# Moving the one-token layer's steps in the last local layer of a decoder, and narrowing its scores to 33 keys

### What does this kernel compute?

```python
for i in range(DEPTH):                 # DEPTH = 6, HEADS = 16, DIM_HEAD = 64, WINDOW = 32
    x = attn_layer(shift_tokens(x), Wqkv[i], q_scale[i], k_scale[i], Wo[i]) + x
    x = ffn_layer(shift_tokens(x), ln_g[i], ln_b[i], W1[i], b1[i], W2[i], b2[i]) + x
# attn_layer: q, k, v of 16 heads, q and k normalised and rotated; a token attends to itself
# and the 32 tokens before it (33 keys); softmax; weighted values; product with Wo
# ffn_layer: layer norm, (a, gate) = xn @ W1 + b1, (a * gelu(gate)) @ W2 + b2
# shift_tokens: half of the channels come from the token before
```

### What was edited?

Score matmuls of the lone token go over 33 columns instead of 128 and stand in slot 8, ahead of the fifth projection; softmax follows in slots 8 and 9. In slot 10 the first two heads of group 11 are turned ahead of the sixth projection, and the lone token's probabilities are turned behind it. The products with the values and with Wo move into group 11's slots 1 and 2, and write to PS[1] instead of OB.

```diff
--- before.py
+++ after.py
@@ -1212,30 +1212,33 @@
             for step in E_POST:
                 chain_pe(pe, 0, step)
 
-            def row_step(slot, layer):
-                if slot == 3:
+
+            def row_step(name, layer):
+                if name == "scores":
                     pe.wait_ge(f_on, rank(ROW) * UNITS // 2)
                     pe.wait_ge(r_q, 1)
                     for c in range(CH):
                         k0 = c * 416 + P + WIN
-                        last = nc.tensor.matmul(OB[0:NH, 0:P], RQ3[:, c, :], QKT[:, k0:k0 + P], start=(c == 0), stop=(c == CH - 1))
+                        last = nc.tensor.matmul(OB[0:NH, P - 1 - WIN:P], RQ3[:, c, :], QKT[:, k0 + P - 1 - WIN:k0 + P],
+                                                start=(c == 0), stop=(c == CH - 1))
                     last.then_inc(r_s, 1)
-                elif slot == 4:
+                elif name == "turn":
                     pe.wait_ge(r_p, 1)
                     nc.tensor.transpose(OB[:, P:2 * P], RPR, ident).then_inc(r_t, 1)
-                elif slot == 5:
+                elif name == "weigh":
                     pe.wait_ge(r_pt, 1)
+                    pe.wait_ge(f_t1, len(NORMED) * 2 * DEPTH)
                     for h in range(NH):
                         r = h % 2
-                        last = nc.tensor.matmul(OB[DH * r:DH * r + DH, 256 + h // 2:257 + h // 2], VF4[:, layer % 2, h, 0:DH], RPT[:, h:h + 1],
+                        last = nc.tensor.matmul(PS[1][DH * r:DH * r + DH, h // 2:h // 2 + 1], VF4[:, layer % 2, h, 0:DH], RPT[:, h:h + 1],
                                                 start=True, stop=True)
                     last.then_inc(r_o, 1)
-                elif slot == 6:
+                elif name == "wo":
                     fturn(pe, 0, layer, "wo")
                     pe.wait_ge(r_ot, 1)
                     pe.wait_ge(ld_fo[layer % 2], 16 * (layer // 2 + 1))
                     for c in range(CH):
-                        last = nc.tensor.matmul(OB[:, 272:273], WF[layer % 2][1][:, c, :], ROUT[:, c:c + 1], start=(c == 0), stop=(c == CH - 1))
+                        last = nc.tensor.matmul(PS[1][:, 16:17], WF[layer % 2][1][:, c, :], ROUT[:, c:c + 1], start=(c == 0), stop=(c == CH - 1))
                     last.then_inc(tile[0], 1)
 
             def core(g, p, layer, slot, amid):
@@ -1260,9 +1263,12 @@
                 if slot == AHEAD and g + 1 < 2 * DEPTH:
                     heads_of(g + 1, 1 - p, 0)
                     heads_of(g + 1, 1 - p, 1)
+                    if g == ROW:
+
+                        project(1, layer, 5)
+                        row_step("turn", layer)
                 if g == ROW:
                     amid()
-                    row_step(slot, layer)
                     return
                 if slot < UNITS and slot % 2 == 0:
 
@@ -1308,7 +1314,7 @@
                     if u % 2 == 0 and n:
                         pe.wait_ge(f_on, rank(g) * UNITS // 2 + k)
                     if u == 0 and g == ROW + 1:
-                        pe.wait_ge(tile[0], at(layer, "woe") + 1)
+                        pe.wait_ge(r_pt, 1)
                     for j in range(2):
                         c = (2 * j + r) * (DH + 1)
                         terms = [(j, layer % 2)] if p == 0 else [(2 * j, layer % 2), (2 * j + 1, 2)]
@@ -1316,6 +1322,8 @@
                             last = nc.tensor.matmul(OB[:, c:c + DH + 1], PTF4[:, n % 2, i, :], VF4[:, buf, 4 * k + 2 * j + r, :],
                                                     start=(i == terms[0][0]), stop=(i == terms[-1][0]))
                     last.then_inc(f_o, 1)
+                if g == ROW + 1 and slot in (1, 2):
+                    row_step(("weigh", "wo")[slot - 1], layer)
 
             def tail_step(name, q, layer):
                 fo, f1, f2 = WF[layer % 2][1:]
@@ -1378,9 +1386,11 @@
                   (5, AFTER): (0, 1), (6, AFTER): (2,), (7, AFTER): (3,), (8, AMID): (4,), (8, AFTER): (5,)}
 
             def side(slot, place, tail, proj):
+                if (slot, place, proj) == (8, BEFORE, (1, DEPTH - 1)):
+                    row_step("scores", DEPTH - 1)
                 for name in PE.get((slot, place), ()):
                     if isinstance(name, int):
-                        if proj and proj[1] < DEPTH:
+                        if proj and proj[1] < DEPTH and (name, proj) != (5, (1, DEPTH - 1)):
                             project(*proj, name)
                     elif tail and tail != (0, DEPTH - 1):
                         tail_step(name, *tail)
@@ -1536,9 +1546,11 @@
                 if slot == AHEAD and g + 1 < 2 * DEPTH:
                     heads_of(g + 1, 1 - p, 0)
                     heads_of(g + 1, 1 - p, 1)
+                    if g == ROW:
+                        project(1, layer, 5)
                 if g == ROW:
                     amid()
-                    if slot == 3:
+                    if slot == 9:
                         act.wait_ge(r_mx, 1)
                         nc.scalar.activation(RPR[0:NH, P - 1 - WIN:P], OB[0:NH, P - 1 - WIN:P], ACT.Exp, bias=RST[0:NH, 0:1], scale=1.0,
                                              accum_out=RST[0:NH, 1:2]).then_inc(r_e, 1)
@@ -1627,7 +1639,7 @@
                     project(1, DEPTH - 1, "nr")
                 for name in SIDE.get((slot, place), ()):
                     if isinstance(name, int) or name == "nr":
-                        if proj and proj[1] < DEPTH and (slot, name, proj) != (9, "nr", (1, DEPTH - 1)):
+                        if proj and proj[1] < DEPTH and (proj != (1, DEPTH - 1) or slot < 9):
                             project(*proj, name)
                     elif tail and tail != (0, DEPTH - 1):
                         tail_step(name, *tail)
@@ -1867,24 +1879,15 @@
                             last = nc.vector.tensor_copy(RQ[rows, r::NH + 2].unsqueeze(2), QKT[rows, 0:CH * 416].rearrange("p (c k) -> p c k", c=CH)[:, :, P - 1:P])
                         last.then_inc(r_q, 1)
                     amid()
-                    if slot == 3:
+                    if slot == 8:
                         dve.wait_ge(r_s, 1)
                         nc.vector.tensor_reduce(RST[0:NH, 0:1], OB[0:NH, P - 1 - WIN:P], AXX, ALU.max, negate=True).then_inc(r_mx, 1)
+                    elif slot == 9:
                         dve.wait_ge(r_e, 1)
                         nc.vector.reciprocal(RST[0:NH, 2:3], RST[0:NH, 1:2]).then_inc(r_rc, 1)
                         dve.wait_ge(r_rc, 1)
                         probs = RPR[0:NH, P - 1 - WIN:P]
                         nc.vector.tensor_scalar(probs, probs, RST[0:NH, 2:3], None, ALU.mult).then_inc(r_p, 1)
-                        dve.wait_ge(r_t, 1)
-                        nc.vector.tensor_copy(RPT, OB[:, P:P + NH]).then_inc(r_pt, 1)
-                    elif slot == 5:
-                        dve.wait_ge(r_o, 1)
-                        nc.vector.tensor_copy(ROUT, OB[:, 256:256 + CH]).then_inc(r_ot, 1)
-                    elif slot == 6:
-                        y = YF3[:, 0, P:P + 1]
-                        fturn(dve, 0, layer, "woe")
-                        nc.vector.tensor_tensor(y, y, OB[:, 272:273], ALU.add).then_inc(tile[0], 1)
-                        tail_step("edge", 0, layer)
                     return
                 if slot < UNITS:
                     n = unit(g, slot)
@@ -1898,6 +1901,17 @@
                             out=NSF[:, n % 3, i * seg:(i + 1) * seg], in0=PQ[:, n % 2, i * seg:(i + 1) * seg], in1=mask,
                             scale=-1.0, scalar=BIG, op0=ALU.add, op1=ALU.min, accum_out=NMX[:, n % 3, i:i + 1])
                     last.then_inc(f_mx, 1)
+                if g == ROW + 1 and slot == 0:
+                    dve.wait_ge(r_t, 1)
+                    nc.vector.tensor_copy(RPT, OB[:, P:P + NH]).then_inc(r_pt, 1)
+                elif g == ROW + 1 and slot == 2:
+                    dve.wait_ge(r_o, 1)
+                    nc.vector.tensor_copy(ROUT, PS[1][:, 0:CH]).then_inc(r_ot, 1)
+                elif g == ROW + 1 and slot == 4:
+                    y = YF3[:, 0, P:P + 1]
+                    fturn(dve, 0, layer, "woe")
+                    nc.vector.tensor_tensor(y, y, PS[1][:, 16:17], ALU.add).then_inc(tile[0], 1)
+                    tail_step("edge", 0, layer)
                 amid()
                 if slot >= 3 and slot % 2 == 1 and slot < UNITS + 2:
 
```

### What does the profiler show before the change?

How to read it: one execution, slowest core, us unless ns; L and a number is a source line. 1 busy time by engine, 2 the same in 40 slices (tenths; PEclk the granted TensorE clock), 3 DMA queues, 4 the chain that set the end, 5 groups by cost and what they waited for, 6 DMA issues and landing times.

```text
span 802.5 us, 12329 instructions; the slowest of 8 cores (796.2 to 802.5 us)
## 1 busy us (share of the span) xinstructions
PE 696.6 (87%) x4077; PEld 465.2 (58%) x4077; DVE 418.1 (52%) x1340; ACT 470.7 (59%) x1198; POOL 171.0 (21%) x135
## 2 busy tenths in 40 slices
PE   3799788789988999999977678998989989889885
PEld 1566556547673444443464446767658757767665
DVE  1477787554532423323773355655664565566441
ACT  2677878744554644433313257777677768767463
POOL 0353150030000000000050044412431441243230
PEclk9699999999999999999998899999999999999997
DMA  8900000094000000003000302012011030000000
GB/s 260 276 4 1 2 2 1 2 265 145 1 1 0 1 0 1 0 1 132 0 1 1 132 2 79 1 55 80 1 61 74 1 132 3 29 27 1 2 1 4
DMA packets 13270, 35.70 MB, mean 44 GB/s; under 512 B 1812, under 2 KB 9496, under 8 KB 11800
## 3 DMA queue, kind: packets, MB, share of 16 engines
q1 hardware_dynamic: 13208, 34.91, 13.5%
HBM read 34.84 MB, written 0.07 MB: 44 GB/s over the span
## 4 chain that ended last, share of the span: by engine, by line
PE 57%; DVE 20%; ACT 15%; issue 7%; DMA 1%; SPq 0%; ACTq 0%; DVEq 0%
PE pq L1105 7%; PE pr L1095 7%; PE ps L421 3%; PE pq L1054 3%; PE pq L1130 3%; PE pq L1280 3%; PE ps L1329 3%; DVE CTX L1985 3%; PE pq L699 3%; PE ps L1374 3%; DVE CTX L1973 2%; DVE stat L1969 2%; PE ps L733 2%; ACT REL L1555 2%; PE pr L1316 2%
## 5 line engine op out<-in xcount | busy, mean ns | idle before, releaser
L962 POOL TENSOR_TENSOR CTX<-CTX 128x512 f32<-128x512 f32 x48 | 60.9, 1269 | 230.5 <-DVE CTX L1985 230.5
L1555 ACT ACTIVATE REL<-REL,stat 128x160 f32<-128x160 f32 (+1 forms) x176 | 63.3, 408 | 42.2 <-DVE stat L1897 42.0
L1432 ACT ACTIVATE WORK<-WORK,small 128x256 f32<-128x256 f32 x128 | 63.8, 499 | 25.8 <-DVE small L1711 25.7
L1316 PEld LDWEIGHTS pr<-CTX,REL 128*128 128x128 f32 x544 | 68.3, 191 | 8.6 <-issue 4.8
L1455 ACT ACTIVATE WORK<-pq,VEC 128x512 f32<-128x512 f32 x64 | 43.5, 687 | 50.8 <-PE pq L1105 50.8
L1316 PE MATMUL pr<-CTX,REL 128*128 128x65 f32 x544 | 72.5, 270 | 0.7
L1897 DVE CUSTOM_DVE_ANT_0 REL<-pq,CST 128x160 f32<-128x160 f32 (+1 forms) x176 | 45.8, 304 | 32.7 <-PE pq L1280 32.3
L1711 DVE CUSTOM_DVE_ANT_0 WORK<-pq,REL 128x256 f32<-128x256 f32 x128 | 48.7, 418 | 27.0 <-PE pq L1024 27.0
L1105 PE MATMUL pq<-WORK,MOE 128*128 128x512 f32 x128 | 60.5, 608 | 1.1 <-DVE WORK L1738 1.1
L1095 PE MATMUL pr<-WORK,MOE 128*128 128x512 f32 x128 | 58.6, 595 | 0.0
L946 POOL TENSOR_TENSOR WORK<-WORK,stat 128x2048 f32<-128x2048 f32 x2 | 7.2, 3621 | 231.5 <-DVE stat L1798 231.5
(11 more groups left out here) (276 smaller groups left out, 1513.7 us busy)
## 6 DMA issues: line engine op xcount, KB each, us to landing
MOE<-in_wfq SPq DMA_DIRECT2D x3, 1536.0 KB, 6.3
WORK<-in_wfq SPq DMA_DIRECT2D x3, 1536.0 KB, 6.8
MOE<-in_we SPq DMA_DIRECT2D x2, 2048.0 KB, 13.7
CTX<-in_ctxT SPq DMA_DIRECT2D x1, 3202.0 KB, 26.3
REL<-in_rel SPq DMA_DIRECT2D x1, 3072.0 KB, 17.2
CTX<-in_ctxN SPq DMA_DIRECT2D x4, 768.0 KB
REL<-in_wd SPq DMA_DIRECT2D x1, 2048.0 KB, 22.0
MOE<-in_wfo SPq DMA_DIRECT2D x3, 512.0 KB, 3.5
```

Of the source, the lines that this page charges most:

```text
L962: nc.gpsimd.tensor_tensor(dst, dst, T2F3[:, m % 2, :], ALU.add).then_inc(f_add, 1)
L1316: last = nc.tensor.matmul(OB[:, c:c + DH + 1], PTF4[:, n % 2, i, :], VF4[:, buf, 4 * k + 2 * j + r, :], start=(i == terms[0][0]), stop=(i ...
L1432: last = nc.scalar.activation(NPA4[:, u % 4, i, :], NPA4[:, u % 4, i, :], ACT.Exp, scale=-1.0, bias=small[:, 240 + 2 * (u % 4) + i:241 + 2 ...
L1555: last = nc.scalar.activation(PF3[:, n % 3, c:c + seg], NSF[:, n % 3, r * seg:(r + 1) * seg], ACT.Exp, bias=NMX[:, n % 3, r:r + 1], scale= ...
```

### What were the times without the change?

| | before |
|---|---|
| median of 3 runs | 806.59 us (805.6 to 821.58) |
| profiled execution | 804.3 us |
| span in the profile, slowest core | 802.5 us |
| spans of the 8 cores | 796.2 to 802.5 us |
| mean granted clock, core 4 | 0.960 |
| PE, ACT, DVE, POOL busy | 87%, 59%, 52%, 21% |
| group ROW and the steps beside it | about 743 to 768 us |
| group 11 | about 768 to 788 us |
| tail of tile 1, to the end | about 788 to 802.5 us |

### Faster or slower?

The kernel now needs 3.8% more time.

| | before | changed |
|---|---|---|
| first comparison, median | 814.09 us (4 runs, 805.6 to 828.75) | 835.36 us (4 runs, 833.79 to 882.32) |
| ratio of the first comparison | | 1.0383 [1.0338, 1.0428] |
| both again on one chip, median | 828.43 us (7 runs) | 841.41 us (6 runs) |
| ratio on one chip | | 1.0127 [1.004, 1.0215] |
| profiled execution / slowest core's span | 804.3 / 802.5 us | 834.26 / 832.4 us |

What follows compares the result with a forecast made beforehand. It took latency to bound the chain up to the projections, VectorE the projections and TensorE the last group. Terms -2.1 - 0.7 + 0.8 + 0.7 + 2.1 = +0.8 us gave 806.6 us, 803 to 810 us 8 times in 10.

Steps and rivals of the forecast that it cites:

- The feed-forward starts earlier and its activation no longer waits for the softmax: Up to the first projection: score matmuls stop holding the feed-forward, ScalarE no longer idles 2.00 us; about 2.1 us earlier.
- The projections run faster: Projections: the row's output product (2.08 us) leaves them; if the stretch at clock 0.50 shrinks, perhaps another 0.7 us gained.
- The scores delay the fifth projection and the turn delays group 11: Before group 11: scores delay the fifth projection about 0.8 us; waiting for and turning the row costs some 0.7 us net.
- The products of the lone token cost +2.1 in group 11: In the last group, TensorE nearly always on the chain: weighing (1.10 us) and output product (about 1.0) add 2.1 us.
- The rival: Clock falling already before the feed-forward: slower by over 2% (above 822.7 us), chance 0.01; kept down through projections, some 811 us.

### Why was the prediction wrong?

The forecast was a sum of +0.8 us and no visible change. The main cause of the slowdown that is the change's own: TensorE's granted clock falls to 0.50 at the border to group 11 or just inside it and is at 0.50 for 13 to 21 us of that group, so that group 11 takes 28.4 to 32.0 us instead of 20.6 to 22.0. With the wait ahead of the turn filled with unused matmuls and the lone token's one-column products mostly left out, and nothing else changed, group 11 took 20.8 us on all eight cores and the kernel 826.66 us against 828.43 of the kernel before on the same chip; cores without the 0.81 clock described below took 800.0 us in the median, against 812.5 changed and 801.7 before. Either edit alone left it at 29.4 to 32.3 and 26.4 to 30.6 us.

- The feed-forward starts earlier and its activation no longer waits for the softmax (forecast -2.1 us): right in kind, measured -1.75 us on all but one core.
- The projections run faster (forecast -0.7): 1.98 instead of 3.48 us for the first four matmuls on core 0, but half of the cores of the kernel before had 1.98 already, and on core 0 the fourth projection then ran at half clock, 2.08 us for its two matmuls.
- The scores delay the fifth projection and the turn delays group 11 (forecast +1.5 together, so +0.8 for this stretch with the line above): from the first projection to group 11's first scores it was 13.3 to 15.3 us instead of 11.8 to 12.5, so +1 to +3. About 1 us of it is one VectorE instruction that took 1.28 us instead of 0.23.
- The products of the lone token cost +2.1 in group 11: this is the step that failed. It counted two products "at full clock" and nothing for a fall of that clock. At half clock they took 5.1 us on one core, and group 11's own matmuls took nearly double too (eight of them 1.60 us instead of 0.84). The +2.1 of the forecast was 6.4 to 11.4 us. The term was also short at full clock: the output product was put at about 1.0 us, half of the 2.08 us read in the trace before, but in that trace the clock was 0.50 for about the first 0.4 us of it only. At clock 1.00 it took 1.84 to 1.90 us, so the two products come to 3.0.
- The rival was a clock that falls before the feed-forward and is low "down to the end of the projections", with some 811 us. The mechanism was right and its place wrong, so it is chance that 811 is close to the 812.5 us of the cores without the 0.81 clock. On one core of eight the clock did fall before the feed-forward (its twelve matmuls took 2.63 us instead of 1.60, and the 1.75 us were not won). On all of them the fall that counts came later, in the one part of the end where TensorE is the chain without a gap, and where half a clock costs most. The trace before held a sign of it: on four of its eight cores the clock was 0.50 for 3.4 us in group 11, which took 22.0 us there instead of 20.6. The forecast read a core without it. A change that thins out TensorE's work in one stage and puts a wait at the next one's door had to be tried against every fall of the clock, not against one.

The remaining 20 us of the first ratio (1.0383, some 31 us) are not the change's. The granted clock was 0.81 from about 165 to 325 us on two to eight cores of every trace but the first one of the kernel before, in code that the change doesn't touch. The unedited kernel before, on the same chip, had it on four cores: 821.1 to 827.4 us against 797.6 to 803.4 on the others. Beside each other on one chip the ratio was 1.0127 [1.004, 1.0215], and cores without the 0.81 clock went from a median of 801.7 to 812.5 us. No core of the profile before had the 0.81 clock; the only hint was that one of the three runs before had taken 821.58 us, outside the forecast's 803 to 810. What brings the 0.81 clock was not tested.

How the clock decides was not measured. What the runs show is what TensorE did before it moved. It fell around a wait of 2.1 to 2.4 us and the thin start of group 11 behind it (on core 0 TensorE was busy for 0.93 of the 2.00 us in which the clock fell), and, with the wait filled, behind or in the middle of 32 one-column matmuls. It fell in the kernel before, too, when a wait was put ahead of group 11, but there it rose after 6 us on core 2, and group 11 took 22.4 to 22.5 us on five cores and 26.2 to 26.5 on two. With the one-column products it stayed down for up to 20 us. The Trainium skill, TensorE: Matmul & The Clock Gate, Part 1, says that "the default state is throttled, and activity releases the throttle". The trace agrees as to the fall behind a wait; but on core 0 the clock stayed at 0.50 from 768 to 784 us while the profile has TensorE busy for 4.00 us of every 4.00. Left open is which of group 11's own matmuls hold the clock down once it is low: even without most of the lone token's products, and with the wait left in, it was low for 14 us on most cores. Nor was the part of the added filler told apart: it took away the wait and added dense matmuls at once.

### What carries over to other kernels?

Before steps are moved out of a stage, read the granted clock in the next stage as a resource: a hole of 2.4 us and thin work ahead of a stretch where TensorE is the chain cost some 5 to 8 us in it, beyond the 3 us of added matmuls. The 32 one-column matmuls here filled TensorE's busy time, and the clock fell in or behind them all the same, so such matmuls stood better beside latency-bound work, as before, than in front of dense work. Read every core of the trace, since the one that is read may be the one without the fall, and check at which clock a duration was taken before it is halved. And compare two kernels by cores at the same clock in the code that they share, on one chip: here two thirds of the first difference lay in that code.

### What was not expected of the hardware?

A VectorE TENSOR_SCALAR over 16x33 elements in SBUF took 0.23 us in the kernel before, beside an idle GpSimd, and 1.27 to 1.28 us in the changed one, on all eight cores. On core 0 it started together with a GpSimd TENSOR_TENSOR of 1.26 us (763.16 and 763.15 us) and ended with it. The VectorE TENSOR_TENSOR instructions ahead of it, which read PSUM, took 0.68 us beside GpSimd as without it. The Trainium skill, GPSIMD Engine Reference, Specifications, says that GpSimd's SBUF interfaces are shared with VectorE, with contention for VectorE instructions in a 2-port perf mode or with two SBUF inputs. The trace agrees as far as it goes: the instruction ended with that of GpSimd, and those that read PSUM took no longer; in which mode it ran, the trace doesn't show. The delay puts 1.05 us into the wait ahead of group 11.

The 0.81 clock came on pairs of neighbouring cores: in the kernel before run again cores 0 and 1 and cores 4 and 5 had it, while cores 2, 3, 6 and 7 of the same two dies ran the same code at 1.00.
